# Linear-bias causal attention: the triangle moves from TensorE matmuls to a masked maximum on VectorE and a select on Pool

## The chip, the cores and the metric

One core of one Trainium2 chip. The metric is the device time of one execution in microseconds (us), lower is better. Four compute engines matter here: PE (TensorE), DVE (VectorE), ACT (ScalarE) and POOL (GpSimd); SP issues most DMAs. Each engine works through its own queue in the order in which it was written; semaphores join them.

## What is computed

Eight batches of 512 tokens with 128 channels pass through four layers (attention, then a feed-forward part, each behind a layer norm and with a residual add). The change lies in the attention of the second layer, with 16 heads of 8 channels:

```
s = einsum('bhqd,bhkd->bhqk', q, k) / sqrt(dh)
s = s + slopes[:, None, None] * (i - j)
s = where(j <= i, s, -1e30)
out = einsum('bhqk,bhkd->bhqd', softmax(s), v)
```

So query i sees the keys j up to i alone, and the bias is linear in i - j with one slope per head.

## The kernel before, in words

The program runs six stages one after the other: block attention (0), a quantized feed-forward part (1), linear-bias attention (2, called "alibi" in the code), a ternary feed-forward part (3), full attention (4) and a joint tail (5). The three attentions are one class, `Attention`; the code branches on `self.kind`.

**Two score passes.** The softmax needs the row maximum before the exponentials. So PE computes the scores twice. In the first pass (`scores`, line 340) queries lie on partitions; a block of 128 queries meets its causal span of 128, 256, 384 or 512 keys, and DVE takes the maximum of each row with `tensor_reduce` (`maxima`, line 673), negated, into `mx`. There are 64 such blocks per batch. The maxima are transposed on PE, copied by ACT to `mT`, and written by two DMAs of SP into row 63 of the stacked queries `Qst`. In the second pass (`score_t`, line 320) keys lie on partitions, the subtraction of the maximum comes out of the matmul through that row, and ACT takes the exponentials of two heads at a time into `Pr` (`exps`, line 579). PE then multiplies `Pr` with the values (`pv`, line 363), four heads at once in four groups of columns.

**The triangle.** In both passes every block ends in a 128x128 corner that the diagonal cuts. Before, PE adds -1e30 there: two further matmuls (64 rows each, the two halves of an identity against the two halves of a triangle) accumulate onto each of the 64 + 64 score blocks of a batch, at lines 333 and 335 and at lines 357 and 359.

**Frames and slots.** The work is software-pipelined over batches. A frame is 16 slots (`slots`, line 119). Frame f does, in slots 0 to 7, the groups 8 to 15 of batch f-1 (a group is 4 heads against one block of 128 keys, its span 512, 384, 256, 128 in turn), in slots 8 to 15 the groups 0 to 7 of batch f; beside them the maxima of the batch that comes next. Group g's `pv` stands in PE's queue in the slot after its exponentials. In an odd slot PE's queue reads: odd head of the first pair, two fills for maxima, even head, even head of the second pair, `pv` of the group before, a fill, odd head of the second pair, a fill. In an even slot it is: first pair, two fills, second pair, `pv` of the group before. A single step of other work (transposes, projections) ends a slot (`misc_step`).

**What else hangs on the frame.** In slot 0 Pool normalises the batch after next (`norm_apply`, line 2820: four operations behind DVE's statistics). In slot 2 PE transposes it, in slots 3 and 4 it projects queries and keys. Pool splits each of them into three bf16 parts, four operations on 128x512 for the queries, then four for the keys (`split`, line 790), each counted by the semaphore `s_split`. SP's queue is written by hand (line 917 on):

```
if s in (6, 14) and f.valid():
    sp.wait_ge(self.s_mT.sem, ...)          # then two DMAs Qst<-mT
if s in (5, 7) and nxt.valid():
    part_out(nxt, (s - 5) // 2)             # six DMAs, waits for s_split
if s == (5 if f.c == -1 else 8) and nxt.valid():
    stack(nxt, 0)
```

So in each frame the six DMAs with the parts of the queries stand in SP's queue ahead of the two DMAs that bring the maxima of slots 8 to 15 into `Qst`; `score_t` of slot 8 waits for those (`ready_t`: `s_mrow`).

Of the kernel before, what the change touches and what calls it, by code (L numbers as in the profile page):

```python
# [14 lines left out]
BF16 = mybir.dt.bfloat16  # L15
ALU = mybir.AluOpType
# [127 lines left out]
class Attention(Stage):  # L144
# [13 lines left out]
    def signals(self, _):  # L158
# [37 lines left out]
        self.s_rec = self.s_cT_sb = s("context_operand", 4)  # L196
        self.s_biased = s("biased", 1)
        self.s_cT_read = self.s_cT_sb if self.kind == "block" else self.s_ctx
        self.s_q_out = s("q_out", 96, 1)
# [106 lines left out]
    def tensor(self, pe):  # L306
# [13 lines left out]
        def score_t(b, g, tile, a, last):  # L320

            if not last:
                ready_t(b, g, tile)

            q, jt = divmod(g, NT)
            W = self.width(jt)
            rows = slice(64 * a, 64 * a + 64)
            out = ps[:, 2 * tile + a, 0:W]
            tri = self.kind == "alibi"
            mm = pe.matmul(out, k.Kst[rows, b.par, 2 * q + tile, P * jt:P * jt + P],  # L330
                           k.Qst[rows, b.par, 2 * q + tile, T - W:T], start=True, stop=not tri)
            if tri:
                pe.matmul(ps[:, 2 * tile + a, 0:P], k.ident_h[rows, 0, :], k.tri_kq[rows, 0, :],  # L333
                          start=False, stop=False)
                mm = pe.matmul(ps[:, 2 * tile + a, 0:P], k.ident_h[rows, 1, :], k.tri_kq[rows, 1, :],  # L335
                               start=False, stop=True)
            if last:
                mm.then_inc(self.s_scores_t.sem, 1)

        def scores(n, c, i):  # L340

            pair, fills = self.fills(c)
            if i >= len(fills):
                return
            a, u, its = fills[i]
            rows = slice(64 * a, 64 * a + MROW)
            if u == 0:
                pe.wait_ge(self.s_stacked.sem, self.s_stacked.at(n))
            pe.wait_ge(self.s_max.sem, self.s_max.at(n, self.freed(c, i)))
            for it in its:  # L350
                W, lo = self.span(it), self.place(its, it)
                tri = self.kind == "alibi"
                mm = pe.matmul(ps[:, 4 + a, lo:lo + W], k.Qst[rows, n.par, pair, P * it:P * it + P],  # L353
                               k.Kst[rows, n.par, pair, 0:W], start=True, stop=not tri)
                if tri:
                    end = slice(64 * a, 64 * a + 64)
                    pe.matmul(ps[:, 4 + a, lo + W - P:lo + W], k.ident_h[end, 0, :], k.tri_qk[end, 0, :],  # L357
                              start=False, stop=False)
                    mm = pe.matmul(ps[:, 4 + a, lo + W - P:lo + W], k.ident_h[end, 1, :], k.tri_qk[end, 1, :],  # L359
                                   start=False, stop=True)  # L360
            mm.then_inc(self.s_scores.sem, len(its))

        def pv(b, g, lo, hi):
# [209 lines left out]
    def scalar(self, act):  # L573
# [35 lines left out]
        def frame(f):  # L609
            prev, nxt = f.plus(-1), f.plus(1)  # L610
            for s, (b, g), (pb, pg), _ in slots(f):
# [29 lines left out]
                elif s in (6, 14) and f.valid():  # L641
                    half = (s - 6) // 8
                    act.wait_ge(self.s_mT_ps.sem, self.s_mT_ps.at(f, half + 1))
                    act.wait_ge(self.s_mrow.sem, self.s_mrow.at(f.plus(-1), 32 * (half + 1)))
                    act.activation(k.mT[:, half, :], misc[0:32, 0:P], ACT.Copy).then_inc(self.s_mT.sem, 1)
                    if self.kind == "block":
# [21 lines left out]
    def vector(self, dve):  # L668
# [4 lines left out]
        def maxima(n, c):  # L673
            pair, fills = self.fills(c)
            half, i = divmod(pair, 4)
            for a, u, its in fills:
# [4 lines left out]
                for it in its:  # L681
                    W, lo = self.span(it), self.place(its, it)
                    at = 16 * a + 4 * i + it
                    bank = self.bank_m(n, u) if self.kind == "full" else 4 + a
                    dve.tensor_reduce(k.mx[:, half, at:at + 1], ps[:, bank, lo:lo + W], AX_X,  # L685
                                      ALU.max, negate=True).then_inc(self.s_max.sem, 1)

# [98 lines left out]
    def gpsimd(self, pool):  # L786
# [46 lines left out]
        def early(f, point):  # L833
            if self.guest:
                self.guest.early_gpsimd(pool, f, point)

        def frame(f):
            prev, nxt = f.plus(-1), f.plus(1)
# [39 lines left out]

        frames(pool, frame)

# [1695 lines left out]
def constants():  # L2576
# [30 lines left out]
class Kernel:  # L2607


    def __init__(self, nc, ctx, dram, out):  # L2610
# [72 lines left out]
        self.nlater = self.const("nlater", F32)  # L2683
        self.tri_kq = self.const("tri_kq", BF16)
        self.tri_qk = self.const("tri_qk", BF16)
        self.ident_h = self.const("ident_h", BF16)
        self.ident_b = sb("ident_b", [P, P], BF16)
# [154 lines left out]
    def load_extra(self, sp, at):  # L2842
# [8 lines left out]
        for par in range(2):  # L2851
            for a in range(2):
# [9 lines left out]
                else:  # L2862
                    todo.append((Kst[r:r + n, par], bc(off, n)))
        for dst, src in todo:
            sp.dma_start(dst, src).then_inc(self.s_extra, 16)
# [91 lines left out]
```

## Time and profile before

| what | us |
|---|---|
| runs | 2218.25, 2217.85, 2210.37 |
| median | 2217.85 |
| span of the profiled execution, first to last instruction | 2215.5 |
| the change's stage: first group of batch 0 to the last exponential of batch 7 | 687.9 to 1046.5 |
| PE busy | 1867.7 (84% of the span) |
| DVE busy | 1282.6 (58%) |
| ACT busy | 1049.3 (47%) |
| POOL busy | 712.8 (32%) |

The page gives the profiled execution's span; its own time with what lies around the span isn't listed apart, and the span lies between the shortest and the median run. Busy time of an engine is the union of its instructions; a PE that is busy need not be at its peak, since matmuls overlap. The share over the whole program says little here, because only stage 2 is changed: there the views by stretch, by shape and in order of time have to be read. Frames of stage 2 follow one another every 46 us or so.

### The profile page before, as it was taken

What the parts mean: (1) busy time and instruction counts of PE and PEld (TensorE: products, weight loads), DVE (VectorE), ACT (ScalarE), POOL (GpSimd) and SP (SyncE); (2) the same over time, 40 slices, a digit from 0 to 9 for tenths busy, and PEclk for the clock granted to TensorE, in tenths of its full rate; (3) what the DMA queues carried; (4) which work ended last, traced back from release to release, by engine and by line L of the source; (5) the groups of instructions that cost most, each with busy time, mean ns of one, the idle gap of its engine ahead of it and who ended that gap; (6) DMA issues with size and microseconds to landing.
All of it is one profiled execution on the core that took longest, in us unless ns stands there. A gap on an engine that the chain in (4) does not pass through costs nothing.

```text
span 2215.5 us, 34423 instructions
## 1 busy us (share of the span) xinstructions
PE 1867.7 (84%) x12909; PEld 864.2 (39%) x12909; DVE 1282.6 (58%) x2930; ACT 1049.3 (47%) x1768; POOL 712.8 (32%) x796
## 2 busy tenths in 40 slices
PE   2788788756569989998999999899999967999998
PEld 0233233224344555554444444333333324444443
DVE  1666666637767666673110111489989916776663
ACT  1266565532123655565222222188888854445432
POOL 3176666545532322220110011122233115443330
PEclk9799999867868999998899999799999978999999
DMA  8323343000023343220000002143223110000000
GB/s 195 66 58 67 71 87 65 1 11 1 1 57 59 68 89 77 59 59 2 2 0 1 0 1 57 26 89 60 59 58 81 36 48 1 1 10 5 6 5 15
DMA packets 70270, 91.58 MB, mean 41 GB/s; under 512 B 13228, under 2 KB 63772, under 8 KB 65228
## 3 DMA queue, kind: packets, MB, share of 16 engines
q1 hardware_dynamic: 64536, 84.42, 18.5%
q10 hardware_dynamic: 5568, 4.96, 0.7%
q8 instruction: 103, 1.69, 0.3%
q14 instruction: 63, 0.52, 0.1%
HBM read 49.10 MB, written 39.85 MB: 40 GB/s over the span
## 4 chain that ended last, share of the span: by engine, by line
PE 52%; issue 5%; DVE 5%; ACT 4%; DMA 2%; SPq 1%; POOL 1%; DVEq 0%; POOLq 0%; ACTq 0%
PE ps L1401 9%; PE ps L417 5%; DVE mx L685 3%; PE ps L2798 3%; PE ps L391 3%; PE ps L375 3%; PE ps L2078 2%; PE ps L403 2%; PE ps L2080 2%; PE ps L2096 2%; PE ps L353 2%; PE ps L330 2%; PE ps L1391 2%; DMA Qst<-mT 1%; PE ps L1771 1%
## 5 line engine op out<-in xcount | busy, mean ns | idle before, releaser
L685 DVE TENSOR_REDUCE mx<-ps 128x1 f32<-128x512 f32 (+3 forms) x1536 | 755.8, 549 | 255.8 <-PE ps L353 121.4
L593 ACT ACTIVATE Pr<-ps 128x1024 f32<-128x1024 f32 (+3 forms) x512 | 350.1, 705 | 233.0 <-PE ps L335 117.4
L586 ACT ACTIVATE Pr<-ps 128x512 f32<-128x512 f32 x512 | 274.6, 600 | 48.4 <-PE ps L391 43.1
L353 PE MATMUL ps<-Kst,Qst 63*128 63x512 bf16 (+3 forms) x1024 | 235.2, 326 | 60.8 <-DVE mx L685 38.2
L330 PE MATMUL ps<-Qst,Kst 64*128 64x512 bf16 (+3 forms) x1024 | 229.2, 324 | 48.6 <-issue 32.1
L375 PE MATMUL ps<-Pr,V 128*32 128x512 f32 (+3 forms) x2048 | 204.5, 473 | 4.4 <-ACT ctxU L599 3.1
L403 PE MATMUL ps<-Kst,Qst 63*128 63x512 bf16 x512 | 169.3, 401 | 6.6 <-DVE mx L685 4.4
L417 PE MATMUL ps<-Pr,V 128*32 128x256 f32 x2048 | 165.1, 394 | 8.4 <-ACT ctxU L599 7.5
L2826 POOL TENSOR_TENSOR ve<-mv,eps 128x4 f32<-128x4 f32 x41 | 8.8, 214 | 502.4 <-DVE mv L2815 502.4
L391 PE MATMUL ps<-Qst,Kst 64*128 64x512 bf16 x512 | 154.4, 388 | 14.9 <-issue 9.0
L1509 DVE SCALAR_TENSOR_TENSOR f_shared<-ps,w_L_s_w,f_own 128x512 f32<-128x512 f32 x32 | 23.4, 748 | 230.6 <-ACT f_own L1462 199.6
L353 PEld LDWEIGHTS ps<-Kst,Qst 63*128 63x128 bf16 x1024 | 75.4, 96 | 188.2 <-DVE mx L685 156.6
L330 PEld LDWEIGHTS ps<-Qst,Kst 64*128 64x128 bf16 x1024 | 73.0, 96 | 135.7 <-issue 75.9
L1401 PE MATMUL ps<-f_shared,w_L_h2T 128*128 128x512 f32 x256 | 113.0, 595 | 6.2 <-ACT f_shared L1455 6.2
L1401 PE MATMUL ps<-f_shared,w_L_h1T 128*128 128x512 f32 x256 | 112.2, 595 | 5.6 <-ACT xT L1467 4.8
L1536 POOL TENSOR_TENSOR X<-X,ctxU 128x512 f32<-128x512 f32 x8 | 10.1, 1267 | 309.4 <-DVE ctxU L1517 309.4
L357 PE MATMUL ps<-tri_qk,ident_h 64*128 64x128 bf16 x512 | 93.9, 227 | 0.0
L827 POOL TENSOR_TENSOR rec<-dn,mone 128x16 f32<-128x16 f32 x32 | 93.0, 2906 | 0.0
L359 PE MATMUL ps<-tri_qk,ident_h 64*128 64x128 bf16 x512 | 92.7, 224 | 0.0
L335 PE MATMUL ps<-tri_kq,ident_h 64*128 64x128 bf16 x512 | 84.8, 223 | 0.0
L333 PE MATMUL ps<-tri_kq,ident_h 64*128 64x128 bf16 x512 | 84.7, 223 | 0.0
L417 PEld LDWEIGHTS ps<-Pr,V 128*32 128x32 f32 x2048 | 40.8, 108 | 93.4 <-issue 72.9
(342 smaller groups left out, 3355.5 us busy)
## 6 DMA issues: line engine op xcount, KB each, us to landing
Qst<-parts_scratch SPq DMA_DIRECT2D x48, 384.0 KB, 6.0
Kst<-parts_scratch SPq DMA_DIRECT2D x48, 384.0 KB, 8.4
parts_scratch<-qpart SPq DMA_DIRECT2D x48, 192.0 KB, 2.7
parts_scratch<-kpart SPq DMA_DIRECT2D x48, 192.0 KB, 2.7
parts_scratch<-qpart SPq DMA_DIRECT2D x48, 128.0 KB, 2.6
parts_scratch<-kpart SPq DMA_DIRECT2D x48, 128.0 KB, 2.7
parts_scratch<-qpart SPq DMA_DIRECT2D x48, 64.0 KB, 2.3
parts_scratch<-kpart SPq DMA_DIRECT2D x48, 64.0 KB, 2.3
```

Of the source, the lines that this page charges most:

```text
L330: mm = pe.matmul(out, k.Kst[rows, b.par, 2 * q + tile, P * jt:P * jt + P], k.Qst[rows, b.par, 2 * q + tile, T - W:T], start=True, stop=not ...
L353: mm = pe.matmul(ps[:, 4 + a, lo:lo + W], k.Qst[rows, n.par, pair, P * it:P * it + P], k.Kst[rows, n.par, pair, 0:W], start=True, stop=not ...
L357: pe.matmul(ps[:, 4 + a, lo + W - P:lo + W], k.ident_h[end, 0, :], k.tri_qk[end, 0, :], start=False, stop=False)
L375: mm = pe.matmul(ps[32 * a:32 * a + 32, 6, lo:hi], k.V[:, b.par, jt, 4 * q + a, :], k.Pr[:, g % 2, a, lo - (T - W):hi - (T - W)], start=jt ...
L391: pe.matmul(ps[:, self.bank_t(b, g, j), :], k.Kst[rows, b.par, 2 * q + tile, P * jt:P * jt + P], k.Qst[rows, b.par, 2 * q + tile, :], star ...
L403: pe.matmul(ps[:, self.bank_m(n, u), :], k.Qst[rows, n.par, pair, P * it:P * it + P], k.Kst[rows, n.par, pair, :], start=True, stop=True). ...
L417: mm = pe.matmul(ps[32 * a:32 * a + 32, 6, lo:hi], k.V[:, b.par, jt, 4 * q + a, :], k.Pr[:, g % 2, a, lo:hi], start=jt == 0 and half == 0, ...
L586: act.activation(k.Pr[:, g % 2, 2 * (j // 2) + 1 - j % 2, :], ps[:, self.bank_t(b, g, j), :], ACT.Exp).then_inc(self.s_exp.sem, 1)
L593: act.activation(k.Pr[:, g % 2, 2 * tile:2 * tile + 2, 0:W], ps[:, 2 * tile:2 * tile + 2, 0:W], ACT.Exp).then_inc(self.s_exp.sem, 1)
L685: dve.tensor_reduce(k.mx[:, half, at:at + 1], ps[:, bank, lo:lo + W], AX_X, ALU.max, negate=True).then_inc(self.s_max.sem, 1)
L827: pool.tensor_tensor(k.rec[:, :, :], k.dn2[:, :, :], k.mone[:, 0:1].unsqueeze(2).broadcast_to([P, NT, 4]), ALU.pow) .then_inc(self.s_part. ...
L1401: mm = pe.matmul(ps[:, at + m, :], w[:, kt, P * m:P * m + P], src[:, kt, :], start=kt == 0, stop=kt == self.KT - 1)
```

## The change

PE loses the four triangle matmuls per pair of blocks, in stage 2 alone. The constants for them (`tri_kq`, `tri_qk`, `ident_h`) and their three DMAs at the start of the program go too.

For the maxima DVE runs `tensor_tensor_reduce` in place of `tensor_reduce`: it adds a mask to the scores (a row of 384 zeros and then the triangle, which SP loads once into `cT[:, 1, :]`, read from its end so that the triangle always meets the diagonal corner), writes the sum to `vs` and takes the maximum. It isn't negated any more; ACT's copy to `mT` does that with scale -1.

For the exponentials nothing is masked ahead of ACT. Pool sets those above the diagonal to zero afterwards, with one `affine_select` per group on the corner of all four heads (128 x 4 x 128), and `pv` waits for it (`s_cut`). Pool's queue for this stage is written anew (`cut_frame`): after the select of each slot come the norm (slot 0) or two of the eight steps of the splits (slots 4 to 7).

```
-            mm = pe.matmul(out, k.Kst[...], k.Qst[...], start=True, stop=not tri)
-            if tri:
-                pe.matmul(ps[:, 2 * tile + a, 0:P], k.ident_h[rows, 0, :], k.tri_kq[rows, 0, :], ...)
-                mm = pe.matmul(ps[:, 2 * tile + a, 0:P], k.ident_h[rows, 1, :], k.tri_kq[rows, 1, :], ...)
+            mm = pe.matmul(out, k.Kst[...], k.Qst[...], start=True, stop=True)
...
@@ def pv(b, g, lo, hi):
+                if self.kind == "alibi":
+                    pe.wait_ge(self.s_cut.sem, self.s_cut.at(b, g + 1))
                 pe.wait_ge(self.s_exp.sem, self.s_exp.at(b, 2 * g + 2))
...
@@ def maxima(n, c):
+                    if self.kind == "alibi":
+                        at_u = u + its.index(it)
+                        dve.wait_ge(self.s_max.sem, self.s_max.at(n, at_u - 1))
+                        dve.tensor_tensor_reduce(k.vs[:, at_u % 2, T - W:T], ps[:, bank, lo:lo + W], k.cT[:, 1, T - W:T],
+                                                 1.0, -3e38, ALU.add, ALU.max, k.mx[:, half, at:at + 1])\
+                           .then_inc(self.s_max.sem, 1)
...
+        def cut(b, g):
+            diagonal = k.Pr[:, g % 2, :, 0:P]
+            pool.wait_ge(self.s_exp.sem, self.s_exp.at(b, 2 * g + 2))
+            pool.affine_select(diagonal, diagonal, [[0, 4], [1, P]], ALU.is_ge, zero, base=0, channel_multiplier=-1)\
+                .then_inc(self.s_cut.sem, 1)
...
+        def cut_frame(f):
+            n = f.plus(1) if f.c >= 0 else f.plus(2)
+            for s, (b, g), _, _ in slots(f):
+                if b.valid():
+                    cut(b, g)
+                if s == 0 and 0 < f.c < NB:
+                    k.norm_apply(pool, n, self, self.s_xnT_ps)
+                if f.c == 0 or not n.valid():
+                    continue
...
+                if 4 <= s <= 7:
+                    j, at = divmod(s - 4, 2)
+                    src, part = ((k.qf, k.qpart), (k.kf, k.kpart))[j]
+                    split_step(n, src[:, :], part, 4 * j, 2 * at)
+                    split_step(n, src[:, :], part, 4 * j, 2 * at + 1)
...
-    c["tri_kq"] = halves(np.where(j[:P, None] > i[None, :P], NEG, 0.0))
-    c["tri_qk"] = halves(np.where(j[None, :P] > i[:P, None], NEG, 0.0))
-    c["ident_h"] = halves(np.eye(P))
+    c["tri_row"] = np.where(j[None, :] - (T - P) > i[:P, None], NEG, 0.0).astype(np.float32)
```

The diff moves instructions in two queues that the prediction speaks of. On POOL, one frame of stage 2 of the kernel before (norm, split of the queries `qf`, split of the keys `kf`):

```order
L2826 TENSOR_TENSOR ve<-mv,eps 128x4
L2830 TENSOR_TENSOR cen<-X,mv 128x512
L2834 TENSOR_TENSOR rstd<-ve,mhalf 128x4
L2838 TENSOR_TENSOR xn<-cen,rstd 128x512
L793 TENSOR_TENSOR qpart<-qf,ones 128x512
L793 TENSOR_TENSOR rest<-qf,qpart 128x512
L793 TENSOR_TENSOR qpart<-rest,ones 128x512
L793 TENSOR_TENSOR qpart<-rest,qpart 128x512
L793 TENSOR_TENSOR kpart<-kf,ones 128x512
```

and the same piece of the change, from the norm in slot 0 to the select of slot 6:

```order
L2873 TENSOR_TENSOR xn<-cen,rstd 128x512
L841 AFFINE_SELECT Pr<-Pr 128x4x128 x4
L852 TENSOR_TENSOR qpart<-qf,ones 128x512
L852 TENSOR_TENSOR rest<-qf,qpart 128x512
L841 AFFINE_SELECT Pr<-Pr 128x4x128
L852 TENSOR_TENSOR qpart<-rest,ones 128x512
L852 TENSOR_TENSOR qpart<-rest,qpart 128x512
L841 AFFINE_SELECT Pr<-Pr 128x4x128
```

What were four steps in a row now stands behind the selects of slots 1 to 4, and has the select of slot 5 in its middle.

On DVE, the first maxima of stage 2 (an even slot with two blocks, then an odd one), before:

```order
L685 TENSOR_REDUCE mx<-ps 128x1 [waits attention_scores,attention_mT_ps,weights,x_done]
L685 TENSOR_REDUCE mx<-ps 128x1 [waits attention_scores] x2
L685 TENSOR_REDUCE mx<-ps 128x1
L685 TENSOR_REDUCE mx<-ps 128x1 [waits attention_scores]
L685 TENSOR_REDUCE mx<-ps 128x1
```

and now:

```order
L680 ISA vs,mx<-ps,cT 128x512 [waits attention_mT_ps,attention_scores,attention_max,weights,x_done]
L680 ISA mx 128x1
L680 ISA vs,mx<-ps,cT 128x512 [waits attention_max,attention_scores]
L680 ISA mx 128x1
L680 ISA vs,mx<-ps,cT 128x128 [waits attention_max,attention_scores]
L680 ISA mx 128x1
L680 ISA vs,mx<-ps,cT 128x384 [waits attention_max]
```

Each maximum is two instructions now: one over the whole block and one that writes the 128x1 result. SP's queue keeps its order.

## Rows read from the trace of the kernel before

**Rows 1.** The page's head: span and number of instructions.
```profile
span 2215.5 us, 34423 instructions
```

**Rows 2.** Busy time by stretch; one frame of stage 2 from 822 to 867 us.
```profile
core 0: us, PE busy (x) PEld busy (x) DVE busy (x) ACT busy (x) POOL busy (x), PEclk, DMA share, GB/s
822.00:867.00 45.00, 41.47 (x549) 23.81 (x549) 29.85 (x77) 26.46 (x42) 10.77 (x11) 0.96 0.34 68
```

**Rows 3.** Waits in stage 2, 700 to 1020 us: total, times, longest.
```profile
PEld ps L353 <- DVE mx L685: 50.0, 90, 1.0
```

**Rows 4.** Chain of work through 822 to 868 us: shares by line.
```profile
by line: PE ps L375 16.7%; DVE mx L685 13.8%; PE ps L353 11.8%; PE ps L330 11.6%; issue 7.8%; PE ps L2798 7.7%; PE ps L359 4.0%; DMA Qst<-mT 3.9%; PE ps L357 3.6%; PE ps L333 3.1%; PE ps L335 3.1%; PE ps L481 2.4%; PE ps L492 2.4%; PE ps L4
```

**Rows 5.** DVE by line and shape, 700 to 1010 us: count | busy us, mean ns.
```profile
L685 DVE TENSOR_REDUCE mx<-ps 128x1 f32<-128x512 f32 x110 | 70.8, 686 | 39.5 <-PE ps L359 37.2
...
L777 DVE TENSOR_TENSOR X<-ps,X 128x512 f32<-128x512 f32 x6 | 4.1, 692 | 2.9 <-PE ps L492 2.9
L2815 DVE BATCH_NORM_AGGREGATE mv<-bn 128x2 f32<-128x6 f32 x28 | 2.7, 157 | 0.2
```

**Rows 6.** DVE by line and shape, the whole span: the running sum of stage 5.
```profile
L1835 DVE TENSOR_TENSOR_SCAN Pr<-decay,f_own 128x512 f32<-128x512 f32 x16 | 19.9, 1252 | 0.5 <-ACT f_own L1806 0.5
```

**Rows 7.** POOL by line and shape, the whole span.
```profile
L793 POOL TENSOR_TENSOR rest<-kf,kpart 128x512 f32<-128x512 f32 x21 | 24.3, 1157 | 1.6
...
L1021 POOL TENSOR_TENSOR Pr<-quant_b,fq_h_scale 128x1408 f32<-128x1408 bf16 x8 | 20.7, 2585 | 34.6 <-DVE quant_b L1011 34.6
...
L2902 POOL MEMSET V<- 128x4096 f32 x1 | 3.5, 3512 | 0.3 <-POOLq L2947 0.3
```

**Rows 8.** In order of time, slots 4 to 8 of one frame: start, us, engine, line.
```profile
858.73 1.93 ACT L593 ACTIVATE Pr<-ps 128x1024 f32<-128x1024 f32 x2
...
858.91 1.04 POOL L793 TENSOR_TENSOR qpart<-qf,ones 128x512 bf16<-128x512 f32 x1 [5.47 <-ACT qf L632]
...
861.26 1.04 POOL L793 TENSOR_TENSOR qpart<-rest,ones 128x512 bf16<-128x512 f32 x1
...
862.38 1.15 POOL L793 TENSOR_TENSOR qpart<-rest,qpart 128x512 bf16<-128x512 f32 x1
...
863.24 0.81 ACT L593 ACTIVATE Pr<-ps 128x768 f32<-128x768 f32 x1 [0.80 <-PE ps L335]
...
863.56 3.91 SPq L899 DMA_DIRECT2D parts_scratch<-qpart  x6
...
865.94 0.27 ACT L645 ACTIVATE mT<-ps 32x128 bf16<-32x128 f32 x1 [0.39 <-PE ps L469]
...
867.51 1.23 SPq L928 DMA_DIRECT2D Qst<-mT  x2
...
870.04 0.40 PE L330 MATMUL ps<-Qst,Kst 64*128 64x512 bf16 x2 [1.67 <-issue]
```

**Rows 9.** In order of time, slots 0 to 2 of the same frame.
```profile
847.28 1.94 ACT L593 ACTIVATE Pr<-ps 128x1024 f32<-128x1024 f32 x2 [1.07 <-PE ps L335]
...
850.16 0.20 POOL L2826 TENSOR_TENSOR ve<-mv,eps 128x4 f32<-128x4 f32 x1 [28.81 <-DVE mv L2815]
...
852.40 1.04 POOL L2838 TENSOR_TENSOR xn<-cen,rstd 128x512 f32<-128x512 f32 x1
...
853.23 0.85 PE L375 MATMUL ps<-Pr,V 128*32 128x384 f32 x8
```

**Rows 10.** In order of time, slots 8 and 9 of that frame.
```profile
870.59 1.94 ACT L593 ACTIVATE Pr<-ps 128x1024 f32<-128x1024 f32 x2 [2.41 <-PE ps L335]
...
873.11 1.07 PE L375 MATMUL ps<-Pr,V 128*32 128x512 f32 x8
```

**Rows 11.** In order of time, the program's first 28 us.
```profile
2.63 0.45 ACTq L2915 DMA_DIRECT2D tri_kq<-in_c_tri_kq  x1
...
4.08 0.45 ACTq L2915 DMA_DIRECT2D w_L_bq<-in_L_bq  x1
...
26.45 0.88 DVE L2810 BATCH_NORM_STATS2 bn<-X 128x6 f32<-128x128 f32 x4 [26.45 <-ACT bq_s L2920]
```

More of the change, by code:

```diff
@@ L328, in score_t @@
             out = ps[:, 2 * tile + a, 0:W]
-            tri = self.kind == "alibi"
             mm = pe.matmul(out, k.Kst[rows, b.par, 2 * q + tile, P * jt:P * jt + P],
-                           k.Qst[rows, b.par, 2 * q + tile, T - W:T], start=True, stop=not tri)
-            if tri:
[L333 to L336, printed above, removed]
+                           k.Qst[rows, b.par, 2 * q + tile, T - W:T], start=True, stop=True)
             if last:
@@ L351, in scores @@
                 W, lo = self.span(it), self.place(its, it)
-                tri = self.kind == "alibi"
                 mm = pe.matmul(ps[:, 4 + a, lo:lo + W], k.Qst[rows, n.par, pair, P * it:P * it + P],
[L354 to L360, printed above, removed]
+                               k.Kst[rows, n.par, pair, 0:W], start=True, stop=True)
             mm.then_inc(self.s_scores.sem, len(its))
@@ L644, in frame @@
                     act.wait_ge(self.s_mrow.sem, self.s_mrow.at(f.plus(-1), 32 * (half + 1)))
-                    act.activation(k.mT[:, half, :], misc[0:32, 0:P], ACT.Copy).then_inc(self.s_mT.sem, 1)
+                    act.activation(k.mT[:, half, :], misc[0:32, 0:P], ACT.Copy,
+                                   scale=-1.0 if self.kind == "alibi" else 1.0).then_inc(self.s_mT.sem, 1)
                     if self.kind == "block":
@@ L835, in early, with split_step @@
                 self.guest.early_gpsimd(pool, f, point)
+        zero = pool.to_reg(0.0) if self.kind == "alibi" else None
+        def cut(b, g):
[3 more added lines that the diff above has]
+                .then_inc(self.s_cut.sem, 1)
+        def split_step(n, src, part, at, step):
+            one = k.ones[:, 0:1].broadcast_to([P, T])
+            out, a, b, op = ((part[:, 0, :], src, one, ALU.mult),
+                             (k.rest[:, :], src, part[:, 0, :], ALU.subtract),
+                             (part[:, 1, :], k.rest[:, :], one, ALU.mult),
+                             (part[:, 2, :], k.rest[:, :], part[:, 1, :], ALU.subtract))[step]
+            if step:
+                pool.wait_ge(self.s_split.sem, self.s_split.at(n, at + step))
+            pool.tensor_tensor(out, a, b, op).then_inc(self.s_split.sem, 1)
+        def cut_frame(f):
[7 more added lines that the diff above has]
+                    continue
+                if s == 4:
+                    pool.wait_ge(self.s_q.sem, self.s_q.at(n))
+                    pool.wait_ge(self.s_split.sem, self.s_split.at(n.plus(-1), 8))
+                    pool.wait_ge(self.s_q_out.sem, self.s_q_out.at(n.plus(-1)))
+                if s == 6:
+                    pool.wait_ge(self.s_k.sem, self.s_k.at(n))
+                    pool.wait_ge(self.s_split.sem, self.s_split.at(n, 4))
+                    pool.wait_ge(self.s_k_out.sem, self.s_k_out.at(n.plus(-1)))
+                if 4 <= s <= 7:
[3 more added lines that the diff above has]
+                    split_step(n, src[:, :], part, 4 * j, 2 * at + 1)
         def frame(f):
@@ L877, in frame @@
                 pool.tensor_tensor(x, x, k.ctx_rows[:, :], ALU.add).then_inc(self.s_x_done.sem, 1)
-        frames(pool, frame)
+        frames(pool, cut_frame if self.kind == "alibi" else frame)
     def sync(self, sp):
@@ L2863, in load_extra @@
                     todo.append((Kst[r:r + n, par], bc(off, n)))
+        if at.kind == "alibi":
+            todo.append((self.cT[:, 1, :], d["c_tri_row"]))
         for dst, src in todo:
```

10 lines of the change are left out of this document (5 added, 5 removed).

## Prediction

> **What bounds the kernel now.** I read the views in this order: the page's head for the span [rows 1]; busy time by stretch, to see the changed stage alone; the waits and the chain of work in it; DVE and POOL by shape, for prices; then the instructions in order of time through one frame. The stretch view [rows 2] is to be read across: in 45 us PE is busy 41.5, DVE 29.9, ACT 26.5, POOL 10.8, at a granted clock of 0.96 (nearly always the upper of its two levels). So PE looks like the bound. The chain of work says how far that holds [rows 4]: the four triangle lines L333, L335, L357 and L359 make 3.1 + 3.1 + 3.6 + 4.0 = 13.8% of a 46 us frame, 6.3 us, or 0.4 us per slot. That is the most that their removal can give. But the same row has 13.8% for DVE's maxima and 3.9% for the DMA into `Qst`, and the waits show PE held up by DVE's maxima [rows 3]: some slots are closed by DVE or by a transfer, and they give nothing back when PE has less to do.
>
> The instructions in order of time show where a frame is longest. Through slots 4 to 8 [rows 8]: Pool splits the queries in four steps from 858.91 to 863.53; then SP issues their six DMAs, 863.56 to 867.47; the two DMAs with the maxima, whose data ACT had ready at 866.21, go out only at 867.51 behind them; and PE sits idle for 1.67 us until they have landed, at 870.04. The split is thus already on the path that opens slot 8.
>
> **The change, part by part.** The sum is made against the profiled execution's span, 2215.5; that is 2.35 below the median of the runs, and I carry the difference over unchanged.
>
> *The opening.* Three DMAs leave ACT's queue: 4.08 - 2.63 = 1.45 us [rows 11], and DVE's first work waits for ACT's last preparation. **-1.4 us.** The mask's own load is issued by SP ahead of stage 2, while stage 1 runs: nothing.
>
> *Triangles on PE.* 0.4 us in each slot that PE bounds. Below I grant it to slots 8, 10, 12 and 14 (even ones, with two blocks of maxima), **-1.6 us** a frame, and not where Pool, DVE or a DMA closes the slot.
>
> *Maxima on DVE.* The trace has no such reduction. The nearest row for its main part is the add of a PSUM and an SBUF operand, 692 ns at 512 columns against 686 for the reduction now [rows 5]: I take +10 ns. The second instruction, which writes 128x1, is nearest to the 157 ns aggregate, which overlaps its neighbours: 2.7 us busy for 28, so 0.1 us each. I take 0.1, with bounds 0 (hidden in the next one's start) and 0.16. DVE goes from 29.9 to 29.9 + 64 x 0.11 = 37 us of a 46 us frame: still room. In an odd slot four maxima stand ahead of the slot's last fill, +0.44, which eats the 0.4 of PE there. **0**. An upper bound for the main part is the scan, the one DVE row that carries a value from column to column: 1252 ns [rows 6]; that is a rival below.
>
> *The select on Pool, C.* No row shows it. Below: a memset, one stream, 3512 ns for 4096 columns, so 0.44 for 512 [rows 7]. Above: 2.6 us, a two-operand row of 1408 columns. Nearest is arithmetic on 128x512, 1.04 to 1.16 us; **I take C = 1.1**. For handing over I take 0.08 (SP followed the split's last step by 0.03, 863.53 to 863.56 [rows 8]).
>
> Where it is hidden: ACT's exponentials of group g end at the close of its slot, and `pv` of g stands later in the next slot. Behind the spans 384, 256 and 128 there are 1.2 us or more, which cover C. Behind a span of 512 they don't: in the frame of slot 8 the exponentials end at 870.59 + 1.94 = 872.53, and `pv` began at 873.11 [rows 10]. With C it begins at 873.8: **+0.7** in slot 9. (Slots 5 and 13 have a projection between, slot 1 is next.)
>
> *The norm in slot 0.* Pool is in order: first the select of group 8, from 847.28 + 1.94 + 0.08 = 849.3 to 850.4; then the norm, which began at 850.16 and ended at 852.40 + 1.04 = 853.44 [rows 9], now 853.73; then the select of group 9, to 854.85. `pv` of group 9 stood at 853.23, now at 854.95: **+1.7** for slot 2 and everything behind it.
>
> *The split in slots 4 to 7.* This is the largest term. The first pair of steps now stands behind the select of group 12, which waits for exponentials that end at 858.73 + 1.93 = 860.66: select 860.75 to 861.85, pair of steps (2.3 us as now) to 864.15. Then the select of group 13 (its exponentials end at 863.24 + 0.81 = 864.05): to 865.3. Second pair to 867.6, where the split ended at 863.53. Everything behind it on SP moves along: six DMAs to 871.5, the two with the maxima, their landing, slot 8 at 874.1 instead of 870.04: **+4.1**. Slots 5 to 7 lie beside this path, so what PE gains there is lost. The keys' split ends 6 us later too (874.6 for 868.3); their stacked copies are wanted in slot 14, 17 us behind slot 8, and had over 3 us to spare, so I cost that at nothing; if that cover goes, PE's first fill of slot 14 is late next.
>
> *The sum.* A full frame: -1.6 + 0 + 0.7 + 1.7 + 4.1 = +4.9. Six frames (1 to 6) have norm and split: 29.4. Frame 0 has slots 8 to 15 alone: -0.9. Frame 7 has the norm and no split: +0.8. Opening -1.4. **+28 us**: span 2243.5, median **2246**.
>
> A page's price, by itself: the Trainium skill, GPSIMD Engine Reference (§ 3.1), gives a tight one-input loop 1.8 cycles per element, 768 ns for 512 (no run here shows it); by it the three Pool terms become 3.7 + 1.1 + 0.4, and the estimate of the whole is about +17 us, 2235.
>
> **Rivals.**
>
> *The triangles were the bound, and Pool's select hides* (faster). For it: 13.8% of the chain. Its place is slots 8 to 15 and 0 to 4, and its price 13 x 0.4 = 5.2 us a frame. It decides only if the select costs under 0.3 us, so that norm and `pv` are not pushed; even a free select leaves the second pair of steps behind the exponentials of group 13, 864.05 + 2.3 = 866.4, and +2.9. Net -2.3 in six frames, -3.2 and -6.4 in frames 0 and 7, opening: -25, 2193. Chance 7%.
>
> *It cancels* (no change). The select at the memset's rate: split +3.4, norm +0.7, slot 9 +0.1; DVE's second instruction hidden, so that slots 3, 11 and 13 give 0.4 each too, -2.8 in all: +1.4 a frame, some +5 in sum, 2222. Chance 11%.
>
> *DVE becomes the bound.* If the maximum with its running value goes at the scan's 1252 ns for 692, it costs 560 more at 512 columns, 350 at the mean span of 320: 64 of them 22 us, so DVE has 29.9 + 22 + 7 = 59 us in a frame of 46. That is +13 for some seven and a half frames: about 2315. Against it: only one operand lies in SBUF, as in the add. Chance 8%. The Trainium skill, Vector Engine (DVE) Microarchitecture Reference (§ Points that are easy to get wrong), says that two such sources that aren't bf16 halve an accumulating operation's throughput when both lie in SBUF; by the letter it leaves this one out, since the scores are in PSUM.
>
> *The select is slow.* C = 2.6: split +7.1, norm +4.7, slot 9 +2.2, and 2.4 more where 1.2 us of cover no longer do: about +96, 2314. Chance 8%.
>
> **The numbers.** My forecast (2230 to 2290 with its unknowns) has 66%. A measurement of this kernel tells about 0.5% from no change, 11 us. Faster by more: 7%. Within: 11%. Slower: 66 + 8 + 8 = 82%. The range 2220 to 2315 leaves out the first rival, the lower part of the second and the upper part of the third.
>
> **What would show it.** Right: in the new trace PE idles 5 to 6 us ahead of slot 8 in six frames, with SP's six query DMAs starting some 4 us later after the maxima's copy than now; `pv` of slots 2 and 9 waits for Pool; frames of about 51 us; a select row near 1.1 us; DVE near 37 us in a frame. Wrong: no idle time there, or a stage 2 that DVE fills, or frames under 46 us.

## Result, and the profile after

The changed kernel took 2244.18 us at the median (2235.07 to 2248.01, 4 runs) beside 2215.95 of the kernel before (the three runs shown above and a fourth, 2214.06): a ratio of 1.012, 95% interval 1.0093 to 1.0148, slower by 28 us where 28 were forecast. Its profiled execution has a span of 2245.9 us against 2215.5 [rows 1]. The page's head, and the busy time by stretch: one frame of stage 2 (the answer to [rows 2]), then stage 2 from its first to its last exponential, then the same stretch of stage 4.

```profile
span 2245.9 us, 31439 instructions
```
```profile
838.40:888.00 49.60, 37.10 (x309) 14.09 (x305) 32.02 (x146) 26.42 (x45) 21.82 (x28) 0.88 0.33 65
...
688.72:1067.72 379.00, 288.73 (x2325) 106.12 (x2321) 235.73 (x1069) 205.76 (x334) 153.75 (x203) 0.88 0.29 57
1460.72:1830.52 369.80, 340.19 (x3257) 110.48 (x3253) 311.33 (x590) 302.09 (x583) 84.14 (x83) 0.98 0.29 59
```

The same two stretches of the kernel before:

```profile
687.93:1046.46 358.53, 327.92 (x4289) 184.86 (x4285) 232.72 (x597) 210.97 (x334) 75.17 (x76) 0.96 0.31 61
1437.63:1799.87 362.24, 336.89 (x3257) 110.50 (x3253) 310.81 (x590) 302.02 (x583) 84.25 (x83) 0.99 0.29 60
```

Stage 2 is 20.5 us longer, although PE is busy 39 us less in it and DVE only 3 more. Stage 4, whose code is the same, is 7.6 longer. The other 2.3 of the 30.4 are the net of small differences elsewhere; the largest is stage 0, whose code is the same too, with 381.0 for 376.9 from its first exponential to its last.

What the new operations cost, from DVE and POOL by line and shape, stage 2 (beside [rows 5, 7]); DVE first:

```profile
L680 DVE CUSTOM_DVE_ANT_0 vs<-ps,cT 128x512 f32<-128x512 f32 x118 | 76.6, 686 | 53.9 <-PE ps L348 53.8
...
L680 DVE DVE_READ_ACCUMULATOR2_ANT mx<- 128x1 f32 x472 | 39.1, 83 | 0.0
```
```profile
L841 POOL TENSOR_SCALAR_AFFINE_SELECT Pr<-Pr 128x512 f32<-128x512 f32 x127 | 80.3, 634 | 232.3 <-ACT Pr L584 231.7
```

The masked maximum takes 686 ns, as long as the plain one, and its second instruction overlaps the next maximum: 3.0 us more DVE for 472 maxima. The select takes 634 ns where 1.1 us was assumed.

The stretch that the prediction put first, slots 4 to 8 in order of time (beside [rows 8]):

```profile
872.01 1.94 ACT L584 ACTIVATE Pr<-ps 128x1024 f32<-128x1024 f32 x2
...
874.02 0.63 POOL L841 TENSOR_SCALAR_AFFINE_SELECT Pr<-Pr 128x512 f32<-128x512 f32 x1 [3.12 <-ACT Pr L584]
874.62 1.04 POOL L852 TENSOR_TENSOR qpart<-qf,ones 128x512 bf16<-128x512 f32 x1
...
875.74 1.16 POOL L852 TENSOR_TENSOR rest<-qf,qpart 128x512 f32<-128x512 f32 x1
...
877.01 0.63 POOL L841 TENSOR_SCALAR_AFFINE_SELECT Pr<-Pr 128x512 f32<-128x512 f32 x1
...
877.61 1.04 POOL L852 TENSOR_TENSOR qpart<-rest,ones 128x512 bf16<-128x512 f32 x1
...
878.73 1.15 POOL L852 TENSOR_TENSOR qpart<-rest,qpart 128x512 bf16<-128x512 f32 x1
...
878.80 0.27 ACT L636 ACTIVATE mT<-ps 32x128 bf16<-32x128 f32 x1 [0.67 <-PE ps L460]
...
879.91 3.91 SPq L939 DMA_DIRECT2D parts_scratch<-qpart  x6
...
883.86 1.22 SPq L968 DMA_DIRECT2D Qst<-mT  x2
...
886.38 0.61 PE L331 MATMUL ps<-Qst,Kst 64*128 64x512 bf16 x2 [4.95 <-issue]
```

Each pair of split steps stands behind a select. The split ends at 879.88, SP's six DMAs go out at 879.91, and the maxima, ready at 879.07, leave at 883.86. PE idles 4.95 us ahead of slot 8, where it idled 1.67. (Its row says "issue": the profile names no releaser. That PE waits there for the maxima is in the code, `s_mrow`, and the experiments on SP's queue bear it out.) From slot 7's first exponential to slot 8's it is 7.8 us in each of six frames; before it was mostly 3.8. In what follows a slot's length is always that distance.

One thing was not in the forecast: the granted clock falls there. Busy time by stretch around that idle time, after (three stretches) and before (two):

```profile
881.30:886.30 5.00, 0.13 (x3) 0.00 (x0) 0.78 (x4) 0.38 (x1) 4.07 (x5) 0.62 0.68 156
886.30:889.90 3.60, 3.27 (x21) 0.90 (x22) 2.21 (x9) 2.83 (x4) 0.63 (x1) 0.50 0.75 174
...
891.90:896.00 4.10, 4.10 (x22) 1.33 (x20) 2.63 (x10) 2.00 (x3) 1.27 (x2) 0.50 1.00 188
```
```profile
868.30:870.00 1.70, 0.07 (x2) 0.00 (x0) 0.42 (x1) 0.00 (x0) 0.00 (x0) 1.00 0.24 53
870.00:874.00 4.00, 3.86 (x55) 2.04 (x55) 2.71 (x6) 3.19 (x4) 0.00 (x0) 1.00 0.82 190
```

After the 5 us without work the granted clock stands at the lower of its two levels (0.50, that is 1.2 GHz) until past 896: the two 512-column matmuls that open slot 8 take 0.61 us together for 0.40, and `pv` of slot 9 takes 1.94 for the 1.07 of [rows 10]:

```profile
889.93 1.94 PE L366 MATMUL ps<-Pr,V 128*32 128x512 f32 x8 [0.28 <-POOL Pr L841]
```

After the 1.7 us of before the clock stays at 1.00 in this frame. These two frames are extremes. In all six frames of the changed kernel the clock stands at 0.50 when slot 8 opens, until 5 to 10 us after PE's first matmul. In the kernel before it falls at that place too in three frames of six, for 3.4 us each, once behind the same 1.67 us of idle time:

```profile
732.10:736.10 4.00, 3.99 (x47) 2.51 (x47) 2.23 (x6) 2.82 (x4) 0.00 (x0) 0.60 0.88 201
```

The low clock is paid for in slot 9: it takes 3.5 and 3.8 us in the two frames where the low clock ends within 6 us, 4.3 to 4.4 in the four where it lasts 7 to 10, and 2.8 to 3.3 in the kernel before. That the idle time alone brings the low clock on isn't shown; the experiment on the clock comes back to it.

### The profile page after: what moved, and what is told of

The parts are those of the page before. It is cut to its first block, busy times and chain, and to the rows that moved or that the text cites. A ratio compares the mean times of both kernels' runs of the same rounds, so it can differ in the third digit from the quotient of the medians.

```text
span 2245.9 us, 31439 instructions
## 1 busy us (share of the span) xinstructions
PE 1834.1 (82%) x10861; PEld 780.9 (35%) x10861; DVE 1286.2 (57%) x3442; ACT 1044.1 (46%) x1768; POOL 791.2 (35%) x924
## 4 chain that ended last, share of the span: by engine, by line
PE 41%; issue 5%; ACT 5%; DVE 2%; POOL 1%; DMA 1%; SPq 1%; DVEq 0%; POOLq 0%; ACTq 0%
PE ps L1441 9%; PE ps L408 5%; PE ps L382 3%; PE ps L394 3%; PE ps L2118 2%; PE ps L2120 2%; PE ps L2136 2%; PE ps L2833 2%; PE ps L1431 2%; PE ps L1811 1%; ACT Pr L577 1%; PE ps L1453 1%; DMA Qst<-mT 1%; PE ps L1819 1%; PE ps L2128 1%
## 5 line engine op out<-in xcount | busy, mean ns | idle before, releaser
L684 DVE TENSOR_REDUCE mx<-ps 128x1 f32<-128x512 f32 (+3 forms) x1024 | 534.8, 583 | 165.8 <-PE ps L348 126.2
L680 DVE CUSTOM_DVE_ANT_0 vs<-ps,cT 128x512 f32<-128x512 f32 (+3 forms) x512 | 225.4, 487 | 120.9 <-PE ps L348 118.5
L348 PE MATMUL ps<-Kst,Qst 63*128 63x512 bf16 (+3 forms) x1024 | 223.1, 336 | 68.3 <-DVE mx L684 26.4
L366 PE MATMUL ps<-Pr,V 128*32 128x512 f32 (+3 forms) x2048 | 215.8, 497 | 37.9 <-POOL Pr L841 24.7
L841 POOL TENSOR_SCALAR_AFFINE_SELECT Pr<-Pr 128x512 f32<-128x512 f32 x128 | 81.0, 634 | 233.7 <-ACT Pr L584 233.0
L348 PEld LDWEIGHTS ps<-Kst,Qst 63*128 63x128 bf16 x1024 | 64.8, 97 | 217.3 <-DVE mx L684 97.6
L331 PEld LDWEIGHTS ps<-Qst,Kst 64*128 64x128 bf16 x1024 | 71.5, 97 | 172.3 <-issue 91.2
L366 PEld LDWEIGHTS ps<-Pr,V 128*32 128x32 f32 x2048 | 43.2, 113 | 120.6 <-issue 56.0
L408 PEld LDWEIGHTS ps<-Pr,V 128*32 128x32 f32 x2048 | 40.9, 109 | 96.0 <-issue 74.9
L382 PEld LDWEIGHTS ps<-Qst,Kst 64*128 64x128 bf16 x512 | 32.0, 94 | 119.2 <-ACT Pr L577 71.8
```

The source lines that it names most:

```text
L366: mm = pe.matmul(ps[32 * a:32 * a + 32, 6, lo:hi], k.V[:, b.par, jt, 4 * q + a, :], k.Pr[:, g % 2, a, lo - (T - W):hi - (T - W)], start=jt ...
L382: pe.matmul(ps[:, self.bank_t(b, g, j), :], k.Kst[rows, b.par, 2 * q + tile, P * jt:P * jt + P], k.Qst[rows, b.par, 2 * q + tile, :], star ...
L408: mm = pe.matmul(ps[32 * a:32 * a + 32, 6, lo:hi], k.V[:, b.par, jt, 4 * q + a, :], k.Pr[:, g % 2, a, lo:hi], start=jt == 0 and half == 0, ...
L680: dve.tensor_tensor_reduce(k.vs[:, at_u % 2, T - W:T], ps[:, bank, lo:lo + W], k.cT[:, 1, T - W:T], 1.0, -3e38, ALU.add, ALU.max, k.mx[:, ...
```

## Experiments

**Theory:** Pool's order delays the split, the split delays SP's queue, and with it slot 8; the select adds to that where `pv` waits for it. **Rivals:** the clock falls because PE has less work; the masked maximum costs; the select's own duration is all of it. Each was timed beside the kernel before on the same chip.

**One half at a time.** `max_alone` keeps the masked maxima, the second product's triangles and Pool's old order; `select_alone` keeps the plain maxima, the first product's triangles, and the select.

```diff
# max_alone
+                pe.matmul(ps[:, 2 * tile + a, 0:P], k.ident_h[rows, 0, :], k.tri_kq[rows, 0, :], ...)
...
-                    pe.wait_ge(self.s_cut.sem, self.s_cut.at(b, g + 1))
...
-        frames(pool, cut_frame if self.kind == "alibi" else frame)
+        frames(pool, frame)
# select_alone
+                    pe.matmul(ps[:, 4 + a, lo + W - P:lo + W], k.ident_h[end, 0, :], k.tri_qk[end, 0, :], ...)
...
-                    if self.kind == "alibi":
...
+                    if True:
                         dve.tensor_reduce(k.mx[:, half, at:at + 1], ps[:, bank, lo:lo + W], AX_X, ...)
```

> Half of the change: DVE's masked maxima, no triangle in the first score pass; the exponentials keep their triangle on PE, and Pool's queue is that of the kernel before, with no select. Queue theory: slot 7 is back at 3.8 us and PE's idle time ahead of slot 8 at under 2, the time within 8 us of the kernel before (DVE +0.09 us a maximum, about 5.5 us of DVE work a frame beside a PE that has 3.5 us less), 2208 to 2222. DVE theory (the second instruction of each maximum is what costs): 2230 or more.

> The other half: Pool's select and its new queue with the split's steps spread, no triangle in the second score pass; the maxima keep their triangle on PE and DVE's plain reduction. Queue theory: slot 7 at 7.8 us, nearly the whole loss is here, 2236 to 2250. DVE theory: within 8 us of the kernel before. Clock theory: PE keeps half of the triangles, so the low-clock time is about half way between 28 and 91 us, and the time half way too, some 2230.

Measured: `max_alone` 2201.15 us, ratio 0.9929 (0.9916 to 0.9941); `select_alone` 2244.83, 1.0133 (1.0118 to 1.0148). VectorE's half is a gain, and a larger one than expected (2208 to 2222); Pool's half is the whole loss. The halves don't add up: 0.7% gained and 1.3% lost would make a loss of 0.6%, and the change loses 1.2%. Where Pool's half closes the slots, less work on PE and DVE gives nothing back. The gain lies in stage 2, 346.3 us for 358.5: 0.2 to 0.4 us each in slots 2, 5, 6, 8, 10, 12 and 14, while slot 7 grows by 1.0:

```profile
687.09:1033.39 346.30, 304.51 (x3345) 150.49 (x3341) 237.38 (x1069) 207.18 (x334) 75.10 (x76) 0.95 0.32 63
1424.37:1787.44 363.07, 336.67 (x3257) 110.54 (x3253) 310.84 (x590) 301.95 (x583) 84.12 (x83) 0.99 0.30 60
```

**Pool's half taken out.** `no_cut` is the changed kernel with no select, no wait for it and Pool's old order; it leaves the exponentials above the diagonal as they are. `token_select` keeps everything of the change but lets the select go over 16 columns of a head for 128.

```diff
-            diagonal = k.Pr[:, g % 2, :, 0:P]
+            diagonal = k.Pr[:, g % 2, :, 0:16]        # token_select
```

> The changed kernel without Pool's select and PE's wait for it, and with Pool's old order of steps (the exponentials above the diagonal are left as they are). What it lacks against the changed kernel is the whole price of Pool's half. If select and order on Pool cost the 4.0 + 0.8 + 1.5 us a frame read from the trace, and the fourth stage 7 us: 2244 - 38 - 7, near 2195 to 2200, at or just under VectorE's half alone. If the removal of the second product's triangles is worth what the chain of waits gave it (some 0.2 us in each of 118 slots): 2175 to 2185.

> The changed kernel with a select that goes over 16 columns of each of the four heads in place of 128 (64 in place of 512 elements a partition), everything else on Pool and its order as in the change; the other exponentials above the diagonal are left as they are. If the order on Pool (the second pair of split steps behind the exponentials of group 13) is most of the loss, slot 7 stays some 2.9 us longer than without the select (5.3 to 6 us), and the time is 2215 to 2230. If the select's own duration is most of it, slot 7 falls to under 4 us, the norm and slot 9 return too, and the time is 2200 to 2208.

Measured: `no_cut` 2196.77 us, 0.9907 (0.9884 to 0.993); `token_select` 2219.01, 1.0006 (0.999 to 1.0023). Stages 2 and 4 of `no_cut`, then of `token_select`, and its select:

```profile
680.63:1019.28 338.65, 289.63 (x2325) 103.32 (x2321) 235.32 (x1069) 205.53 (x334) 75.23 (x76) 0.89 0.32 64
1415.04:1778.12 363.08, 335.78 (x3257) 110.56 (x3253) 310.80 (x590) 301.81 (x583) 84.25 (x83) 0.99 0.30 60
```
```profile
683.93:1038.06 354.13, 283.22 (x2325) 102.63 (x2321) 235.34 (x1069) 205.57 (x334) 106.07 (x203) 0.90 0.30 61
1429.30:1798.14 368.84, 339.61 (x3257) 110.42 (x3253) 311.35 (x590) 302.08 (x583) 84.23 (x83) 0.98 0.29 59
```
```profile
L841 POOL TENSOR_SCALAR_AFFINE_SELECT Pr<-Pr 128x64 f32<-128x64 f32 x127 | 32.6, 257 | 252.0 <-ACT Pr L584 251.4
```

With a select of 257 ns slot 7 is still 7.5 us; without the select and its order it is 5.1. So 2.4 of the growth there is order, near the 2.9 that the prediction gave even a free select (my expected 5.3 to 6 was reckoned from too low a base). In stage 2, from `no_cut` to `token_select` 15.5 us come from the order and a short select, and from there to the changed kernel 24.9 from 377 ns more per select. So the select's length is the larger part of what Pool's half costs in stage 2, though not all of it. It acts in other places than the order: of its 3.1 us a frame 0.7 lie in slots 4 to 7, nearly all the rest in slots 1, 2, 9, 10 and 15.

**The clock.** `ballast` is the changed kernel with both triangles put back on PE.

```diff
+                pe.matmul(out, k.ident_h[rows, 0, :], k.tri_kq[rows, 0, :], ...)   # and tri_qk in scores
```

> The changed kernel with the triangle's matmuls of both score products put back on TensorE (they are added as before, then masked a second time by VectorE and Pool; the maxima and the exponentials come out the same). If the stall is SP's queue behind Pool's split, slot 7 (behind which slot 8 opens) stays near 7.8 us, and the time is that of the changed kernel plus what the triangles cost where PE closes a slot, 13 to 20 us: 2255 to 2265. If the loss came from TensorE's clock falling because PE has less work, the clock comes back with the work, and the time is near that of the old kernel, 2215 to 2235.

Measured: 2252.91 us, 1.0161 (1.0136 to 1.0186), slot 7 at 7.6 us. Stages 2 and 4, and waits of PE for the select in stage 2; then those waits in the changed kernel (total, times, longest):

```profile
686.16:1074.50 388.34, 331.81 (x4289) 186.62 (x4285) 238.96 (x1069) 211.62 (x334) 154.41 (x203) 0.94 0.28 56
1466.32:1835.14 368.82, 339.90 (x3257) 110.43 (x3253) 311.21 (x590) 302.12 (x583) 84.25 (x83) 0.98 0.29 59
```
```profile
PEld ps L379 <- POOL Pr L854: 14.5, 18, 1.0
```
```profile
PEld ps L366 <- POOL Pr L841: 34.7, 42, 1.6
```

The clock is better (0.94 for 0.88) and the time is worse, just under what was expected of the queue theory: less work on PE is not what made the change slow. `no_cut` says the same from the other side: with the clock at 0.89 it is 20 us faster than the kernel before at 0.96. One part of the clock theory holds, though. The low-clock time of stage 2 goes with PE's work, not only with its idle time: it is 28 us before and 91 in the change, but 45 in `ballast`, whose idle time ahead of slot 8 is the same (4.7 to 5.2 us), 59 in `select_alone` with half of the triangles, 68 in `swap` below, where that idle time is 1.3 us, and 78 in `no_cut`. Only the time doesn't follow it.

The 43 us of PE work that `ballast` adds lengthen stage 2 by 9. How much of the difference the better clock gives back, and how much lies in slots that PE does not close, isn't separated. Without the triangles PE also waits for the select more than twice as long.

**SP's queue.** In `swap` (the change) and `before_swap` (the kernel before) SP sends the query parts behind the maxima. In `max_act` and `max_act_fix` (both `max_alone` otherwise) and in `after_act` (the change) ACT issues the maxima's DMAs itself.

```diff
-                if s in (5, 7) and nxt.valid():
+                if s in (6, 7) and nxt.valid():                  # swap, before_swap (stage 2 alone), on SP
...
+                    act.wait_ge(self.s_mT.sem, self.s_mT.at(f, half + 1))
+                    act.dma_start(k.Qst[...], k.mT[...])          # max_act, max_act_fix, after_act; SP's are gone
...
+                if s == 6 and f.c == 0:                           # max_act_fix, after_act, on SP
+                    sp.wait_ge(self.s_mrow.sem, self.s_mrow.at(f, 32))
```

> The changed kernel, with SP's two DMAs of the maxima (slot 6) put ahead of the six DMAs of the query parts, in stage 2 alone. Queue theory (the split's steps behind the selects delay the six DMAs, and these delay the maxima, which open slot 8): in the changed kernel the maxima's copy was ready at 879.07 and its DMAs went out at 883.86; with the order turned they go out at once, slot 7 falls from 7.8 us to some 3, so 4.8 us in each of six frames and about 29 in all: some 2215 us, PE's idle time ahead of slot 8 from 4.95 to under 1, and the low-clock time of stage 2 (91 us of 379) falls too if the idle time brings it on. Rival, the clock theory (PE has less to do without the triangles, so the clock is granted lower for that reason): low-clock time stays near 90 us, and the time stays above 2230.

> The kernel before with the same turn of SP's queue in stage 2. Queue theory: the maxima's DMAs go out at 866.3 instead of 867.51, so 1.2 us in each of six frames, 7 us in all, about 0.3% faster than before; slot 7 from 3.8 to about 2.6 us. If slot 8 were opened by something else: no change.

> VectorE's half of the change alone (2201 us), with the two DMAs that carry the maxima into Qst issued by ACT right behind its copy of them, so that they no longer stand behind SP's six query DMAs, and these are not delayed either. If the queue of SP is the path into slot 8, slot 7 goes from 5.0 to about 2.5 us, no later slot grows, and six frames give 10 to 15 us: 2186 to 2192. If PE's or DVE's next limit takes the time back, as it did when the order on SP was swapped in the old kernel: 2198 to 2204.

> VectorE's half of the change with the maxima's DMAs issued by ACT, as before, and in frame 0 SP held until they have landed, so that the key parts and the stacked copies of frame 1 don't go out ahead of them (there they landed 6 us late). If that was what took back the gain of the six frames, frame 0 opens 5 to 7 us earlier and the time is 2193 to 2197. If the gain is lost elsewhere: 2200 to 2204.

> The whole change, with the two DMAs of the maxima issued by ACT (and SP held in frame 0 until they have landed), so that Pool's late split no longer stands ahead of them, and the query parts go out no later than in the change. If SP's queue behind the late split is the path into slot 8, slot 7 falls from 7.8 to under 3 us in six frames. If, with that path gone, what is left of the loss is the select on its own (slot 9, slots 0 to 2) and the fourth stage: 2212 to 2222, still above VectorE's half with the same edit (2196). If the time comes back in full, below 2205, the queue was all of it.

Measured (slot lengths are means over frames 1 to 6):

| kernel | us, median | ratio, interval | slots 6 + 7, us | what grew |
|---|---|---|---|---|
| before, for comparison | | | 6.5 | |
| the changed kernel | | | 10.0 | |
| max_alone | | | 7.2 | |
| swap | 2228.43 | 1.0042 (1.003 to 1.0054) | 4.9 | slot 9, from 4.1 to 5.1 |
| before_swap | 2218.63 | 1.0006 (0.9991 to 1.0022) | 4.8 | slot 14, from 2.4 to 5.1 |
| max_act | 2202.08 | 0.9923 (0.9902 to 0.9945) | 5.6 | the way into the first frame |
| max_act_fix | 2195.65 | 0.9907 (0.989 to 0.9923) | 5.5 | slot 14 by 1.0, which slot 15 gives back |
| after_act | 2226.72 | 1.0033 (1.001 to 1.0057) | 5.0 | slot 14 in two frames, to 6.1 and 6.8 |

(Slots 6 and 7 are taken together, since ACT's issuing puts its next exponentials off by 1 us, from one into the other.)

In all of them the long slot 7 goes, so SP's queue was its cause. Its worth is another matter: `swap`, `before_swap`, `max_act` and `after_act` all missed the time that was expected of them, since another slot grew, and only `max_act_fix` came out as expected, 0.2% below `max_alone` by the ratios, whose intervals just overlap. Sending the query parts later makes the stacked copies late (slot 14, `before_swap`).

In `max_act` stage 2 fell by 13 us, yet the time is that of `max_alone`. SP, no longer held by the maxima, sent the next batch's stacked copies ahead of frame 0's maxima: PE could open that frame only 7.1 us after ACT began to issue these (2.5 after SP did in `max_alone`). With SP held there (`max_act_fix`) it is 2.5 again; the median is 6 us lower, but set against the kernel before on either chip it is 0.2%, and the intervals overlap. What became of the rest of the 13 us isn't known.

In `swap` and `after_act` the select stays on PE's path: stage 2 is 358.1 and 361.5 us, and PE's wait for it is no shorter than in the change (`after_act`, waits):

```profile
PEld ps L366 <- POOL Pr L848: 38.4, 49, 1.6
```

What takes time back there is Pool's order again, one slot further on. Slot 8 opens while Pool is still at the split of the keys, and the select of group 0 starts 1.1 to 1.6 us after its exponentials, in each of six frames of either kernel; in the change it is 0.07. In this frame of `swap` they ended at 871.74:

```profile
872.20 1.16 POOL L852 TENSOR_TENSOR kpart<-rest,kpart 128x512 bf16<-128x512 f32 x1
...
873.31 0.63 POOL L841 TENSOR_SCALAR_AFFINE_SELECT Pr<-Pr 128x512 f32<-128x512 f32 x1
...
874.20 1.06 PE L366 MATMUL ps<-Pr,V 128*32 128x512 f32 x8 [1.96 <-POOL Pr L841]
```

In order of time, slot 8 of `max_act_fix`: ready at 850.82, on the way at 850.84, PE at work at 853.39.

```profile
850.55 0.27 ACT L640 ACTIVATE mT<-ps 32x128 bf16<-32x128 f32 x1 [0.34 <-PE ps L464]
...
850.84 1.17 ACTq L646 DMA_DIRECT2D Qst<-mT  x2
...
853.39 0.40 PE L332 MATMUL ps<-Qst,Kst 64*128 64x512 bf16 x2 [0.70 <-DMA Qst<-mT]
```

`max_act_fix` beats both kernels: VectorE's half of the change, the second product's triangles left on PE, the maxima's DMAs on ACT's queue.

**The split on DVE.** `dve_split` moves both splits from Pool to DVE.

```diff
-                    split_step(n, src[:, :], part, 4 * j, 2 * at)
+                if s in (4, 6): split(m, ...)      # dve, behind the slot's maxima
```

> The changed kernel with the steps that split queries and keys moved from Pool to VectorE (slots 4 and 6, behind that slot's maxima), so that Pool does only selects and the norm. If the path into slot 8 is Pool's in-order queue and SP behind it, slot 7 falls from 7.8 to under 4 us; what stays is the norm behind the select (0.8 us), slot 9 and the longer fourth stage: 2203 to 2218. If the products with V that wait for the select are what costs time in every slot, or VectorE's added work (some 4.5 us a frame) closes slots: 2230 or more.

Measured: 2237.92 us, 1.0098 (1.0083 to 1.0114). Slot 7 falls to 3.9, but slot 5 grows from 2.3 to 3.7 and more: the maxima stand behind the split, and PE waits for them longer than in the changed kernel. The waits of `dve_split`, then of the changed kernel:

```profile
PEld ps L348 <- DVE mx L680: 88.9, 118, 2.6
```
```profile
PEld ps L348 <- DVE mx L680: 58.6, 96, 1.7
```

A miss: the rival that I gave for it came true. Moving the split moved the wait.

**Stage 4.** It is 366 to 370 us in every kernel with the wait for the select, `token_select` included, and 362 to 364 in every kernel without. The trace of the changed kernel counts 723 waits of PE as instructions of their own, that of before 618. `max_waits` is `max_alone` with as many waits in stage 2, on something that is true anyway.

```diff
+                    pe.wait_ge(self.s_exp.sem, self.s_exp.at(b, 2 * g + 1))
                 pe.wait_ge(self.s_exp.sem, self.s_exp.at(b, 2 * g + 2))
```

> VectorE's half of the change alone (2201 us), with one more wait on PE ahead of each group's product with V, on the first half of that group's exponentials, which the wait behind it implies: 128 more PE instructions and no more work. If the fourth stage is longer in the kernels with the select because PE's instructions lie elsewhere and their fetching falls on a small DMA that PE waits for, the fourth stage goes from 363 to 368 to 371 us and the whole to 2206 to 2210. If it is longer because of the clock, Pool or anything that the select itself leaves behind, nothing changes: 2199 to 2204.

Measured: 2208.84 us, 0.9951 (0.9934 to 0.9968), 6 above `max_alone` when each is set against the kernel before on its own chip. Stages 2 and 4, and waits of PE in stage 4; then the same waits of `max_alone`:

```profile
688.80:1032.03 343.23, 302.37 (x3345) 149.57 (x3341) 237.39 (x1069) 207.08 (x334) 75.21 (x76) 0.96 0.32 63
1423.30:1792.72 369.42, 340.14 (x3257) 110.44 (x3253) 311.31 (x590) 302.11 (x583) 84.24 (x83) 0.98 0.30 59
```
```profile
PEld ps L388 <- issue: 29.6, 54, 2.6
...
PEld ps L388 <- DMA Qst<-mT: 11.2, 8, 2.8
```
```profile
PEld ps L386 <- issue: 27.6, 53, 2.6
...
PEld ps L386 <- DMA Qst<-mT: 9.5, 8, 2.2
```

So stage 4 is 6.4 us longer with some 105 more waits on PE in stage 2 and no more work. One trace each would not show it: stage 0, whose code is the same in all, ranges over 374 to 381 us in the fourteen traces. What speaks for it is that stage 4 splits all fourteen as said, `max_waits` on the longer side. The number of PE's instructions as such isn't the cause, since the kernel before has 2048 matmuls more than `no_cut` and stage 4 is 362.2 there and 363.1 here. That it is where the instructions lie, and that their fetching (the page lists DMA queues of kind "instruction") falls on a small transfer that PE waits for, fits the rows, where the waits "issue" and `Qst<-mT` grew by 2.0 and 1.7 us, but was argued, not shown.

## Why the prediction was right, and where not

Means over six frames, from slot 8 of frame 0 to slot 8 of frame 6, against the kernel before, in us a frame:

| term, slots | forecast | the change | `token_select` | `no_cut` |
|---|---|---|---|---|
| split, 4 to 7 | +4.1 | +2.9 | +2.3 | 0.0 |
| norm, 1 and 2 | +1.7 | +0.7 | +0.2 | -0.3 |
| slot 9 | +0.7 | +1.1 | +0.3 | +0.6 |
| triangles, 8, 10, 12, 14 | -1.6 | -1.0 | -1.6 | -1.7 |
| the others | 0 | +0.1 | -0.4 | -0.6 |
| frame | +4.9 | +3.9 | +0.7 | -1.9 |

- *The split, the largest term* (+4.1 a frame): right in place, a good 1 us too large. The row times show the chain as forecast: select, two steps, select, two steps, six DMAs, the maxima, slot 8. From group 12's first exponential to PE's first matmul of slot 8 it is 11.3 us before (858.73 to 870.04 [rows 8]) and 14.4 after (872.01 to 886.38): +3.1. Slot 7 alone grew by 4.0 in a typical frame, but slots 4 to 6 lie beside the same path and lost 0.8.
- *The select, C = 1.1 us*: mis-sized, 634 ns measured, between the memset's 0.44 us and the value taken [rows 7]. An estimate from this row and that of 257 ns for 64 elements is some 200 ns and 0.84 ns an element. The Trainium skill, GPSIMD Engine Reference (§ 3.1), gives 768 ns for 512 elements of a tight loop; the trace is lower. With 0.63 the prediction's own chain ends at 867.1, +3.5; the last 0.4 is that group 13's exponentials ended 3.0 us behind group 12's, where 3.4 was carried over from before. So the second pair of steps does wait for group 13, as the prediction said, and the price of one select comes on top.
- *The norm* (+1.7 by slot 2): +0.7 in slots 1 and 2, since it rests on C.
- *Slot 9* (+0.7): +1.1, in part for another reason. In the frame shown `pv` starts 0.97 us behind the exponentials for 0.59, and then takes 0.87 us longer at the low clock, for which no step stood.
- *Triangles* (-1.6 a frame): the size of what `no_cut` gains in these four slots; with Pool's half only 1.0 is left. Slots 2 and 5 gain 0.5 and 0.8 in `no_cut` too, more than the 0.4 that the prediction took for the most, but slot 7 grows by 1.2 there, so that a whole frame gains 1.9.
- *DVE* (0; 37 us a frame): 0 is right, 32.0 us was measured. The second instruction is hidden, the lower bound.
- *The opening* (-1.4): not to be told. The first exponential of stage 0 comes 1.0 us earlier, but it lies between 81.5 and 85.1 us in the fourteen traces.
- *The sum*: from the first exponential of slot 8 to that of six frames later the changed kernel takes 298.9 us, the old one 275.6: +3.9 a frame where +4.9 was forecast. Stage 2 as a whole lost 20.5 us, not 29. Stage 4 added 7.6 that no step held. The mechanism was right; that the total came out to the microsecond is luck.
- *Rivals*: DVE did not become the bound, and the select was not slow. "The triangles were the bound" has a true half: without Pool's half the kernel is 20 us faster than before. But a select under 0.3 us does not bring that, as it said: `token_select` has one of 257 ns and stays at the time before. That is near what "it cancels" forecast for one of 0.44 us (+5).

## What to carry to other kernels

When an operation moves to an idle engine, look at what stands behind it in that engine's queue, and at which DMA queue waits for that: even a 257 ns select, placed ahead of a split, cost 15.5 of the 20 us that the removed matmuls gave in stage 2. Make a change's halves separately; here one gains 0.7%, the other loses 1.3%, and together they lose 1.2%. A tiny transfer that opens the next step had better not stand behind bulk transfers; here it went to the queue of the engine that wrote its data. Then look for what takes the time back: of five such turns in this kernel four opened another wait.

## What the runs showed of the hardware that was not expected

- Behind 5 us of idle time PE's granted clock was 0.50 in six frames of six, until 5 to 10 us after its next matmul; behind 1.7 to 2.7 us it fell in three frames of six, for 3.4 us.
- With the same idle time, more matmuls on PE brought the low-clock time of the stage from 91 to 45 us (`ballast`), and the kernel was slower all the same.
- DVE's add-and-maximum with an SBUF mask costs what the plain maximum does (686 ns at 512 columns), and reading its accumulator (83 ns) hides in the next.
- In fourteen kernels a later stage with unchanged code took 366 to 370 us where PE had some 105 waits more in an earlier one, and 362 to 364 where it had not.
